# A transformer block on one core: another order of the first loads and placements, and more operands in rounded halves

### What does this kernel compute?

```python
qkv = x @ w_qkv.T + b_qkv
scores = einsum('bhqd,bhkd->bhqk', q, k) / sqrt(hd) + sliding_mask(S)
ctx = einsum('bhqk,bhkd->bhqd', softmax(scores), v)
x = layernorm(x + ctx @ w_out.T + b_out)
w = softmax(top_k(logits, 32))              # all 32 parts
W = einsum('k,kir,kro->io', w, A, B)        # W1 and W2
x = layernorm(x + gelu(x @ W1) @ W2)
```

### Which lines change?

The load of the late constants moves from ScalarE's queue at the start to SyncE's, behind chunk 2. Chunk 3 is loaded ahead of the first residual, and the later loads of x transposed come earlier. The warm-up has six matmuls in place of eight. Chunks are scaled singly up to chunk 3 and from 8 to 15, and in pairs otherwise. The halved chunks are 14, 15, 18, 19, 22, 23, 26, 27 and 28 to 31 (before: 14, 15, 18, 19, 22, 23, 26, 27, 30, 31). From batch 3 on queries and keys, and from batch 2 on values, are projected from rounded halves of x and of the weights: ScalarE makes the high halves and GpSimd the low ones. The first values are placed in three parts. The mask matmuls of the scores come ahead of the wait for the placed queries.

```diff
-WARM = 8
+WARM = 6
-SPLIT_PAIRS = [i for i in range(7, PAIRS) if i % 2]
+SPLIT = [c for c in range(14, 2 * CH) if c % 4 >= 2 or c == 28 or c == 29]
+EARLY = [30, 31]
+X_SPLIT = [3, 2, 4, 5, 6, 7]
...
+            sp.dma_start(late_sb[:, :], late).then_inc(late_loaded, 16)
+            load_chunk(3)
             load_xr(0)
-            for c in range(3, 2 * CH):
+            for c in range(4, 2 * CH):
                 load_chunk(c)
-                if c % 4 == 0 and c // 4 + 2 < B:
-                    load_xT(c // 4 + 2)
-                if c % 4 == 3 and c // 4 + 1 < B:
-                    load_xr(c // 4 + 1)
+                if c % 2 == 0 and 3 <= c // 2 + 1 < B:
+                    load_xT(c // 2 + 1)
+                if c % 4 == 1:
+                    load_xr(c // 4)
...
+                if b >= 3:
+                    pe.wait_ge(w_low, 1)
+                    pe.wait_ge(x_low, X_SPLIT.index(b) + 1)
+                    xh, xl = xTh[:, b, HALO:HALO + S], xTl[:, b, HALO:HALO + S]
+                    for n, o in enumerate((q_ps(b), k_ps(b))):
+                        pe.matmul(o, wqkh[:, n, :], xh, start=True, stop=False)
+                        pe.matmul(o, wqkh[:, n, :], xl, start=False, stop=False)
+                        pe.matmul(o, wqkl[:, n, :], xh, start=False, stop=True).then_inc(qk_ready, 1)
+                    return
...
+                if b >= 2:
+                    pe.wait_ge(w_low, 2)
+                    pe.wait_ge(x_low, X_SPLIT.index(b) + 1)
+                    pe.matmul(v, wvh[:, :], keys(xTh), start=True, stop=False)
+                    pe.matmul(v, wvh[:, :], keys(xTl), start=False, stop=False)
+                    pe.matmul(v, wvl[:, :], keys(xTh), start=False, stop=True).then_inc(v_ready, 1)
...
+                    pe.wait_ge(q0_placed, NQ)
                     pe.wait_ge(kx_cleared, 1)
...
-                pe.wait_ge(qk_placed, (NQ + 1) * (b + 1))
-                if b == 0:
-                    pe.wait_ge(q0_placed, NQ)
                 for j in range(NQ):
                     r = slice(QB * j, QB * (j + 1))
                     pe.matmul(s_ps[:, j, :], pick_bf[r, :], band_bf[r, :, :], start=True, stop=False,
                               skip_group_check=True)
+                pe.wait_ge(qk_placed, (NQ + 1) * (b + 1))
...
-            act.dma_start(late_sb[:, :], late).then_inc(late_loaded, 16)
...
+            def round_x(b):
+                act.wait_ge(xT_loaded[b], 16)
+                act.wait_ge(xT_cleared, 2)
+                act.activation(xTh[:, b, :], xT[:, b, :], ACT.Copy).then_inc(x_high, 1)
...
+            act.activation(wqkh[:, :, :], wqkT[:, :, :], ACT.Copy).then_inc(w_high, 1)
+            act.wait_ge(v_masks_loaded, 16)
+            act.activation(wvh[:, :], wvT, ACT.Copy).then_inc(w_high, 1)
             act.wait_ge(vx_cleared, 2)
-            place_v(0)
+            place_v(0, (0, 1))
             act.wait_ge(kx_cleared, 1)
             for b in range(-1, B - 1):
+                for k in split_in(b, True):
+                    round_chunk(k)
+                if b == 0:
+                    round_x(3)
+                    round_x(2)
+                if b == 1:
+                    round_x(4)
+                    round_x(5)
+                    round_x(6)
                 if b + 2 < B:
                     place_q(b + 2)
                     place_k(b + 2)
                 exponentials(b + 1, 0)
+                if b == 1:
+                    round_x(7)
...
+                if b == -1:
+                    place_v(0, (2,))
                 exponentials(b + 1, 1)
+                if b == -1:
+                    place_v(0, (3,))
+                if b == 1:
+                    place_v(b + 1)
...
-            scale_pair(0)
-            scale_pair(1)
+            scale_chunks(0, 1)
+            scale_chunks(1, 1)
+            scale_chunks(2, 1)
+            scale_chunks(3, 1)
+            pool.wait_ge(w_high, 1)
+            pool.tensor_tensor(wqkl[:, :, :], wqkT[:, :, :], wqkh[:, :, :], ALU.subtract).then_inc(w_low, 1)
+            pool.wait_ge(w_high, 2)
+            pool.tensor_tensor(wvl[:, :], wvT, wvh[:, :], ALU.subtract).then_inc(w_low, 1)
             pool.wait_ge(rowb_made, 1)
             bias_x(0)
-            scale_pair(2)
-            scale_pair(3)
+            split_x(3)
+            scale_chunks(4, PAIR)
+            split_x(2)
+            scale_chunks(6, PAIR)
             pool.wait_ge(consts_made, 2)
             for b in range(B):
+                for k in split_in(b, True):
+                    split_chunk(k)
+                if b == 1:
+                    split_x(4)
+                    split_x(5)
                 if b + 1 < B:
                     bias_x(b + 1)
-                for i in (2 * b + 4, 2 * b + 5):
-                    if i < PAIRS:
-                        scale_pair(i)
-                for k, c in enumerate(split):
-                    if c // 4 == b + 2:
-                        split_chunk(k)
+                for c in range(4 * b + 8, min(4 * b + 12, 2 * CH), PAIR):
+                    if b <= 1:
+                        scale_chunks(c, 1)
+                        scale_chunks(c + 1, 1)
+                        if b == 1:
+                            split_x(6 if c % 4 == 0 else 7)
+                    else:
+                        scale_chunks(c, PAIR)
+                for k in split_in(b, False):
+                    split_chunk(k)
```

More of the change, by code:

```diff
@@ L89, in block_kernel @@
         xT = sb("xT", [P, B, XW])
+        xTh = sb("xTh", [P, B, XW], F32R)
+        xTl = sb("xTl", [P, B, XW], F32R)
+        wqkh = sb("wqkh", [P, 2, D], F32R)
+        wqkl = sb("wqkl", [P, 2, D], F32R)
+        wvh = sb("wvh", [P, D], F32R)
+        wvl = sb("wvl", [P, D], F32R)
         qx = sb("qx", [P, BLOCKS, NQ, QB])
@@ L226, in block_kernel @@
         x1T_split = sem("x1T_split")
+        x_high = sem("x_high")
+        x_low = sem("x_low")
+        w_high = sem("w_high")
+        w_low = sem("w_low")
         wide_high = sem("wide_high")
@@ L258, in chunk_in, with split_in @@
             eng.wait_ge(chunk_loaded[c % UNDER_WAY], 16 * (c // UNDER_WAY + 1))
-        split = [c for i in SPLIT_PAIRS for c in range(i * PAIR, (i + 1) * PAIR)]
+        def split_in(b, early):
+            return [k for k, c in enumerate(SPLIT) if (c in EARLY) == early and c // 4 == (b + 1 if early else b + 2)]
         @block.sync
@@ L342, in values, with keys @@
                     pe.wait_ge(v_turned, b)
-                pe.matmul(windows(ps[:, 5, :], V_STEP, KW + WIN, KW), wvT, windows(xT[:, b, :], 2 * QB, QB, KW),
-                          start=True, stop=True).then_inc(v_ready, 1)
+                v = windows(ps[:, 5, :], V_STEP, KW + WIN, KW)
+                def keys(x):
+                    return windows(x[:, b, :], 2 * QB, QB, KW)
+                if b >= 2:
[5 more added lines that the diff above has]
+                else:
+                    pe.matmul(v, wvT, keys(xT), start=True, stop=True).then_inc(v_ready, 1)
             def scores(b):
@@ L415, in compose @@
                         pe.wait_ge(w1_split, 1)
-                    if c in split:
-                        k = split.index(c)
+                    if c in SPLIT:
+                        k = SPLIT.index(c)
                         n = k % HALVES
@@ L425, in compose @@
                     else:
-                        i = c // PAIR
-                        pe.wait_ge(nar_scaled, i + 1)
+                        pe.wait_ge(nar_scaled, c + 1)
                         mm = pe.matmul(w_ps, parts[:, c % RING, 0:D], parts[:, c % RING, D:], start=start, stop=stop,
@@ L570, in place_k, with place_v @@
                                bias=bqkv[:, 1:2]).then_inc(qk_placed, 1)
-            def place_v(b):
+            def place_v(b, us=range(NQ)):
                 act.wait_ge(v_turned, b + 1)
-                for u in range(NQ):
+                for u in us:
                     r = slice(QB * u, QB * (u + 1))
@@ L585, in round_chunk @@
             def round_chunk(k):
-                c, n = split[k], k % HALVES
-                act.wait_ge(nar_scaled, c // PAIR + 1)
+                c, n = SPLIT[k], k % HALVES
+                act.wait_ge(nar_scaled, c + 1)
                 if k >= HALVES:
-                    act.wait_ge(chunk_done, split[k - HALVES] + 1)
+                    act.wait_ge(chunk_done, SPLIT[k - HALVES] + 1)
                 act.activation(widh[:, n, :], parts[:, c % RING, D:], ACT.Copy).then_inc(wide_high, 1)
                 act.activation(narh[:, n, :], parts[:, c % RING, 0:D], ACT.Copy).then_inc(narrow_high, 1)
+            def round_x(b):
+                act.wait_ge(xT_loaded[b], 16)
+                act.wait_ge(xT_cleared, 2)
+                act.activation(xTh[:, b, :], xT[:, b, :], ACT.Copy).then_inc(x_high, 1)
             def copy_x1T(b):
@@ L618, in _ @@
                 exponentials(b + 1, 0)
+                if b == 1:
+                    round_x(7)
                 if b >= 2:
```

(28 more changed lines are left out.)

### What did one profiled run look like?

How to read it: one execution, slowest core, us unless ns; L and a number is a source line. 1 busy time by engine, 2 the same in 40 slices (tenths; PEclk the granted TensorE clock), 3 DMA queues, 4 the chain that set the end, 5 groups by cost and what they waited for, 6 DMA issues and landing times.

```text
span 109.0 us, 4059 instructions
## 1 busy us (share of the span) xinstructions
PE 102.8 (94%) x1674; PEld 77.5 (71%) x1674; DVE 84.7 (78%) x199; ACT 75.7 (69%) x144; POOL 62.2 (57%) x102
## 2 busy tenths in 40 slices
PE   5999999999999999999999999999899999999940
PEld 2567583776668679488588777678678999898930
DVE  3295989947997999999999899999667267547281
ACT  3169959747699989989989989547992270805350
POOL 8772245242299789868959959920625720300980
PEclk9999999999999999999999999999999999999997
DMA  2899999887897888982000000000000001220033
GB/s 66 260 304 342 329 231 329 236 295 265 233 301 228 280 277 254 291 278 83 0 6 0 0 6 6 0 6 0 0 6 0 0 3 40 62 69 27 0 96 96
DMA packets 10673, 14.46 MB, mean 133 GB/s; under 512 B 1056, under 2 KB 6560, under 8 KB 10656
## 3 DMA queue, kind: packets, MB, share of 16 engines
q1 hardware_dynamic: 10096, 13.75, 40.1%
q10 hardware_dynamic: 560, 0.46, 1.4%
HBM read 13.16 MB, written 1.05 MB: 130 GB/s over the span
## 4 chain that ended last, share of the span: by engine, by line
PE 70%; DVE 12%; POOL 6%; issue 6%; ACT 3%; POOLq 1%
PE ps L429 15%; PE ps L447 10%; PE ps L363 9%; PE ps L387 5%; PE ps L398 4%; PE ps L344 4%; PE ps L458 3%; PE ps L334 3%; ACT vx L576 2%; DVE top L718 2%; PE ps L333 2%; PE ps L441 2%; PE ps L442 2%; PE ps L440 2%; PE ps L453 2%
## 5 line engine op out<-in xcount | busy, mean ns | idle before, releaser
L576 ACT ACTIVATE vx<-v_sb 32x512 f32<-32x512 f32 x32 | 21.3, 665 | 1.5 <-DVE v_sb L681 0.8
L429 PE MATMUL ps<-parts 128*128 128x512 f32 x44 | 21.7, 608 | 0.0
L718 DVE TENSOR_REDUCE top<-ps 128x16 f32<-128x768 f32 x16 | 15.1, 944 | 4.2 <-PE ps L363 4.1
L583 ACT ACTIVATE pr<-pr 128x768 f32<-128x768 f32 x16 | 13.5, 852 | 5.3 <-DVE pr L720 5.3
L887 POOL TENSOR_TENSOR widl<-parts,widh 128x512 fp32r<-128x512 f32 x10 | 12.8, 1284 | 6.0 <-ACT widh L591 6.0
L880 POOL TENSOR_TENSOR parts<-parts,wcol 128x256 f32<-128x256 f32 x16 | 9.7, 614 | 11.5 <-DMA parts<-in_weights 10.5
L563 ACT ACTIVATE qx<-ps,bqm,small_sb 128x256 f32<-128x256 f32 x28 | 13.5, 563 | 3.7 <-PE ps L363 3.6
L720 DVE TENSOR_TENSOR pr<-ps,top 128x768 f32<-128x768 f32 x16 | 15.3, 958 | 0.5
L363 PEld LDWEIGHTS ps<-kx,qx 32*128 32x128 f32 x512 | 15.4, 187 | 0.0
L603 ACT ACTIVATE hT<-ps 128x512 f32<-128x512 f32 x16 | 8.9, 601 | 9.2 <-PE ps L442 7.2
L726 DVE STREAM_TRANSPOSE pT<-pr 128x768 f32<-128x768 f32 x16 | 15.0, 944 | 0.4 <-ACT pr L583 0.4
(11 more groups left out here) (98 smaller groups left out, 185.3 us busy)
## 6 DMA issues: line engine op xcount, KB each, us to landing
parts<-in_weights SPq DMA_DIRECT2D x32, 320.0 KB, 4.1
xr<-in_x SPq DMA_DIRECT2D x8, 128.0 KB, 3.9
xT<-in_x_t SPq DMA_DIRECT2D x7, 128.0 KB, 4.4
out<-yo SPq DMA_DIRECT2D x3, 256.0 KB, 2.3
v_masks_sb<-in_v_masks SPq DMA_DIRECT2D x1, 200.0 KB, 3.7
late_sb<-in_late ACTq DMA_DIRECT2D x1, 192.0 KB, 3.6
wqkT<-in_w_qk_t SPq DMA_DIRECT2D x1, 128.0 KB, 3.2
xT<-in_x_t ACTq DMA_DIRECT2D x1, 128.0 KB, 3.4
```

Of the source, the lines that this page charges most:

```text
L429: mm = pe.matmul(w_ps, parts[:, c % RING, 0:D], parts[:, c % RING, D:], start=start, stop=stop, skip_group_check=True)
L576: act.activation(vx[r, b % 2, :, :, :, u, 0:HD].rearrange("p i w j d -> p (i w) j d"), v_sb[r, :, :].rearrange("p m (j d) -> p m j d", j=N ...
L583: act.activation(p, p, ACT.Exp).then_inc(exp_done, 1)
L718: dve.tensor_reduce(t3, s4, AX.X, ALU.max).then_inc(max_found, 1)
```

### What were the times without the change?

| what | value |
|---|---|
| time, median of 3 runs | 111.21 us (110.79 to 111.72) |
| the profiled execution's own time | 110.87 us |
| its span in the profile | 109.0 us |
| TensorE matmul busy | 102.8 us (94%) |
| TensorE weight load busy | 77.5 us (71%) |
| VectorE busy | 84.7 us (78%) |
| ScalarE busy | 75.7 us (69%) |
| GpSimd busy | 62.2 us (57%) |
| chain that ended last | TensorE 70%, VectorE 12%, GpSimd 6%, issue 6%, ScalarE 3% |

### What was predicted before the run?

TensorE was taken to bound the kernel until about 55 us, its savings counting before about 50 us. Start 0.4 and 0.2 us plus halves 0.75 us make 1.35 us: 111.2 becomes 109.8 us, range 108.2 to 111.4 us.

### What happened to the run time?

Change in run time: +3.3%.

| what | before | after |
|---|---|---|
| time, median | 111.05 us (110.79 to 111.72, 4 runs) | 114.72 us (114.42 to 115.33, 4 runs) |
| ratio | | 1.0328, 95% interval 1.0262 to 1.0394 |
| the profiled execution's own time | 110.87 us | 114.52 us |
| span in the profile | 109.0 us | 112.7 us |
| TensorE matmul busy | 102.8 us | 102.6 us |

The change made the kernel 3.3% slower. The spans differ by 3.7 us, and the start of the last attention, with which the part after the batches begins, by 3.70 us: all of it is lost before, none in the feed-forward stages. Disturbed executions are left out of every ratio here, so a ratio is the number to go by.

What follows compares the result with a forecast made beforehand.

Steps and rivals of the forecast that it cites:

- the added roundings on ScalarE and differences on GpSimd: Extra work for the halves, placed mostly in idle time between 10 and 30 us; nothing taken off the 1.35 us sum.
- the shorter warm-up: At the start, six warm-up matmuls instead of eight end 0.9 us sooner; the load then holds the projection: 0.4 us saved.
- earlier mask matmuls: At the first scores, mask matmuls of 0.34 us run ahead of the wait for the placed queries: 0.2 us saved.
- a load of the first weights at 4.26 us: At the start, the load releasing the first projection's weights would hold it, leaving 0.4 us from the warm-up.
- its strongest case on the other side: GpSimd waits for rounded x, TensorE stalls at chunk 4, placements slip: 112.8 us; slower by over 1% had chance 0.10.
- The halves: Projections fall from 0.86 to 0.72 us, values from 0.65 to 0.54 us; three batches' worth count, 0.75 us.
- savings count up to 50 us: TensorE savings count only before about 50 us; from 49.87 us VectorE is busy 8.78 of 9.03 us.
- The two more halved chunks: In the stretch from 49.87 us, twelve halved chunks instead of ten; their savings drown there, with no gain counted.

### Why was the prediction wrong?

The prediction was 109.8 us, with 108.2 to 111.4 us as its range; the kernel took 114.72 us, against 111.05 us before.

**The cause.** The change moves the placement of the values of batch 2 on ScalarE ahead of the rounding of chunks 14 and 15. The placement takes 2.73 us, and the rounding of chunk 14 slid by 3.89 us (from 29.27 to 33.16 us), the rest of it because it was also moved behind an exponential. GpSimd could not subtract before that, its layer norm of batch 0 stands behind the subtraction in its own list, and TensorE's transposes of batch 0 need that norm: TensorE stood 3.17 us. Put alone into the kernel before, these two moves on ScalarE cost 3.0%; with the placement alone put back in the changed kernel, the ratio fell from 1.0328 to 1.0063. So the order on ScalarE is shown to be the main cause from both sides. With all roundings and differences of x left out of the changed kernel, TensorE still waited 2.73 us there, so they were not the cause.

**The step that failed.** The prediction said that the added roundings on ScalarE and differences on GpSimd "lie mostly in idle time between 10 and 30 us". That was read from busy time, and as a statement on load it was right: in the hole GpSimd itself waited 2.9 us for ScalarE. But it put no price on the order within ScalarE's list. The moved placement stood in the diff (`place_v(b + 1)` where `b` is 1) and had no term in the sum. An engine with idle time still delays everyone behind it when work that nobody is waiting for yet goes ahead of work that heads a chain: the attention, which reads the placed values, came only behind the transposes that were waiting for the rounding.

ScalarE began the rounding at 33.16 us, right behind the placement, although chunk 14 had been scaled by 27.74 us; it stood idle for 1.22 us in between, waiting for the exponential that was next in its list. The Trainium skill says in "PSUM — Partial Sum Buffer", section "Engine vs sequencer instructions", that the queues of ScalarE, VectorE and GpSimdE "are strict FIFO"; this trace agrees, with 5.4 us between the scaled chunk and its rounding, 1.22 us of them idle.

**The clock, which had no term.** Behind the 3.17 us without work the granted clock was 0.50 of 2.4 GHz, which is 1.2 GHz, for 2.8 us at least, and the attention took 2.08 us instead of 1.16 us. With the wait filled by 13 matmuls of zeros the clock stayed at 1.00, and the last attention came 1.05 us sooner behind the transposes, or 0.73 us sooner behind GpSimd's norm, in one profile of each kernel. The ratio to before, 1.0240 (1.0115 to 1.0364), does not settle this, as its interval overlaps that of the changed kernel. As an estimate, 3.17 us of wait and 0.73 to 1.05 us of clock, less the lead of 0.44 us that TensorE had at the scores of batch 3 (31.69 and 32.13 us), make 3.46 to 3.78 us; the last attention was in fact 3.70 us late. What the halves saved behind the hole is not in this sum.

**The start: of the forecast size in the profile, and lost at once.** Forecast were 0.6 us from the shorter warm-up and the earlier mask matmuls; the first scores came 0.53 us earlier in the one profile of each kernel. The mask matmuls gave about 0.2 us, as forecast; the rest is in part chance. The forecast counted on a load of the first weights at 4.26 us, which would hold the projection. The load released them at 3.72 us in this profile, and the first projection began 0.85 us earlier (3.93 and 4.78 us in the chains of waits), but the queries and keys of batch 0 took 0.50 us longer; why, the profile does not show. At the first attention nothing of it was left (19.09 us in both): GpSimd made the difference of x of batch 3 before it scaled chunks 4 and 5, and TensorE waited for chunk 4. The prediction had this wait as part of its strongest case on the other side, at 1.5 us "lost twice", with ScalarE's placements slipping behind roundings. The wait did come and took 0.64 us, of which the list of waits has 0.4 us (the first attention 5.87 us behind the scores of batch 1, against 5.23 us before, and 5.23 us again with the chunks scaled first); on ScalarE the slip was the other way round, a rounding behind a placement.

**The halves: right in size, and they gain nothing.** Forecast were 0.25 us for each batch; a projection fell from 0.86 to 0.71 us and the values from 0.65 to 0.52 us, 0.28 us together. But with the placement of the values put back, the ten halved chunks of before, and chunks 4 and 5 scaled ahead of the difference of x, the kernel was level with before, at a ratio of 1.0001 (0.9943 to 1.0059). The lead of 0.32 us that TensorE had in that kernel at the scores of batch 3 was gone at those of batch 4: it stood 0.50 us ahead of the transposes of batch 0, which the profile puts down to ScalarE's placement of the keys of batch 4 (36.54 us, 36.02 us before). From 40.85 us on VectorE was busy 8.85 of 9.02 us and TensorE only 8.49 us, and from the scores of batch 4 to the last attention it took 37.13 us, against 36.94 us before. The prediction had let savings count up to 50 us; here they were gone by 41 us. VectorE also waited 0.53 us for GpSimd's layer norm of batch 0 in that kernel. This wait and the late keys fit the rounding of chunk 14, which still stood behind an exponential; how much of the missing gain is VectorE's pace and how much this order, no run separates.

**The two more halved chunks.** They were forecast to drown, and the profiles bear that out. TensorE waited 0.62 us for GpSimd's difference of chunk 31, close ahead of the last attention. With the placement put back, once with the twelve chunks and this wait and once with the ten of before and no such wait, the time from the first attention to the last was 59.00 us both times.

### What carries over to other kernels?

When a change reorders an engine's list, price each moved instruction by who waits behind it, not by the engine's idle share: follow the first instruction that is pushed back through every engine to the next place where the busiest one needs it. Here 2.7 us of placement and an exponential went in front of a rounding that headed a chain over GpSimd to TensorE, and cost 3.0% alone.

A saving on the busiest engine counts only up to its next wait for another engine, or to where the next engine is nearly full; look for that point in busy time by stretch, one stretch for each turn of the loop.

### What did the runs show of the hardware?

These holes cost TensorE more than their length, and the bill comes after work has begun again. In three kernels TensorE stood 3.17, 2.73 and 2.77 us before the transposes of batch 0, and each time the granted clock fell to 0.50, which is 1.2 GHz, behind the hole. In two of them it fell only up to a microsecond after TensorE had resumed: with the halves of x left out it was 1.00 from 40 to 41 us, 0.57 from 41 to 42.4 us and 0.50 then, and with the new order on ScalarE put alone into the kernel before it was 1.00 from 40.3 to 41 us, 0.55 in the next microsecond and 0.50 then. In the order of these waits the attention took 2.08, 1.42 and 1.77 us in the chain of waits, against 1.16 us at a granted clock of 1.00. With the hole filled by 13 matmuls of zeros it took 1.16 us again. Behind the waits of 0.62 us in the changed kernel and of 0.50 us with the placement put back, and behind 1.51 us without a matmul in the trace of the kernel with 14 matmuls of zeros, the clock stayed at 1.00.

The Trainium skill names these two levels in "TensorE: Matmul & The Clock Gate", section "What's actually happening", with 1.2 GHz as the idle state and 2.4 GHz as the busy one; the granted clock of 0.50 and 1.00 in these stretches agrees.

The start of a kernel varies by itself: with the same first loads and the same warm-up, the first scores of the changed kernels began between 6.74 and 8.16 us in six profiles, so that a gain of half a microsecond at the start can't be read from a single profile.
